# Reordering the opening and the linear-attention tile loop: tokens first, key-value projections before queries, two banks for the linear values

**Profiler page.** One profiled execution on the slowest core, in us unless ns is written; L12 is line 12 of the kernel. 1 busy time (PEld: TensorE's weight loads), 2 busy tenths in 40 slices (PEclk: granted clock), 3 DMA queues, 4 the chain that ended last, 5 costly groups with the idle time before them and its releaser, 6 DMA issues.

```text
span 590.3 us, 11462 instructions; the slowest of 8 cores (589.1 to 590.3 us)
## 1 busy us (share of the span) xinstructions
PE 505.4 (86%) x3794; PEld 376.7 (64%) x3794; DVE 420.1 (71%) x1218; ACT 400.3 (68%) x793; POOL 265.8 (45%) x465
## 2 busy tenths in 40 slices
PE   1967777898998999999899989999998979777776
PEld 0435555666776886878678778777876759452224
DVE  3877835586788779777778867876567785646995
ACT  1575365678667767766885784676588864688873
POOL 1100536168458636726855763673686121107011
PEclk9997989999999999999999999999999998988999
DMA  6303030002000300300020010010074000000000
GB/s 185 143 2 109 2 109 1 2 1 74 35 2 2 108 1 1 108 1 2 25 84 2 1 38 1 0 38 2 1 256 129 18 1 2 1 1 1 1 1 18
DMA packets 5754, 22.20 MB, mean 38 GB/s; under 512 B 1216, under 2 KB 2368, under 8 KB 4288
## 3 DMA queue, kind: packets, MB, share of 16 engines
q1 hardware_dynamic: 4992, 20.59, 10.5%
q10 hardware_dynamic: 704, 0.89, 0.6%
HBM read 21.21 MB, written 0.26 MB: 36 GB/s over the span
## 4 chain that ended last, share of the span: by engine, by line
PE 25%; issue 21%; ACT 19%; DVE 11%; POOL 8%; POOLq 6%; DVEq 5%; ACTq 4%; DMA 2%
PE pS L881 9%; PE pM L881 8%; PE pO L881 5%; POOL kx L471 5%; ACT pT_cross L706 4%; ACT xp L646 4%; DVEq L1422 4%; ACTq L649 3%; DVE bnst_k L1408 2%; ACT stage L612 2%; POOLq L482 2%; POOLq L480 2%; DMA stage<-w_small 2%; ACT nat L584 2%; PE pT L985 2%
## 5 line engine op out<-in xcount | busy, mean ns | idle before, releaser
L881 PE MATMUL pO<-pT_cross,v 128*128 128x256 f32 (+3 forms) x442 | 94.0, 363 | 0.0
L461 POOL TENSOR_SCALAR nat<-nat,minus_n,rstd_n 128x128 f32<-128x128 f32 x184 | 86.8, 489 | 4.1 <-issue 4.1
L881 PEld LDWEIGHTS pO<-pT_cross,v 128*128 128x128 f32 (+1 forms) x442 | 76.9, 192 | 8.0
L881 PE MATMUL pS<-kx,qk 128*128 128x512 f16 (+1 forms) x384 | 70.4, 333 | 7.4 <-POOL kx L471 4.9
L584 ACT ACTIVATE nat<-pM,gsp 128x256 f32<-128x256 f32 x82 | 36.2, 462 | 59.7 <-PE pM L881 57.7
L985 PE MATMUL pT<-ident,xp 128*128 128x128 f32 (+1 forms) x480 | 65.4, 276 | 2.3 <-ACT pT_cross L584 1.8
L646 ACT ACTIVATE xp<-pS,nmx,expscale 128x1601 f32<-128x1601 f32 x32 | 54.0, 1688 | 13.8 <-DVE nmx L1319 13.7
L881 PEld LDWEIGHTS pS<-kx,qk 128*128 128x128 f16 x384 | 34.7, 98 | 43.8 <-POOL kx L471 6.8
L1421 DVE TENSOR_REDUCE mx<-pS 128x1 f32<-128x1601 f32 x32 | 58.1, 1815 | 4.8 <-PE pS L881 4.7
L881 PE MATMUL pM<-w16m,ctx_space 128*128 128x256 f16 (+1 forms) x456 | 58.0, 277 | 3.6 <-ACT stage L612 2.0
L985 PEld LDWEIGHTS pT<-ident,xp 128*128 128x128 f32 (+1 forms) x480 | 55.2, 142 | 4.5 <-issue 2.7
(11 more groups left out here) (300 smaller groups left out, 1111.6 us busy)
## 6 DMA issues: line engine op xcount, KB each, us to landing
wraw<-wg SPq DMA_DIRECT2D x8, 1024.0 KB, 5.1
wraw<-wp SPq DMA_DIRECT2D x8, 512.0 KB, 6.3
nat<-factors SPq DMA_DIRECT2D x1, 2048.0 KB, 9.4
nat<-ctx_t SPq DMA_DIRECT2D x2, 800.5 KB, 7.5
w16m<-wsyn SPq DMA_DIRECT2D x1, 1024.0 KB, 5.1
w16m<-wout SPq DMA_DIRECT2D x1, 1024.0 KB, 8.9
stage<-w_small ACTq DMA_DIRECT2D x1, 512.0 KB, 10.4
wraw<-w_small SPq DMA_DIRECT2D x2, 256.0 KB, 9.1
```

The source lines that it names most:

```text
L461: i = pool.tensor_scalar(rows_[:, r, :], rows_[:, r, :], minus_n[:, r:r + 1], rstd_n[:, r:r + 1], ALU.add, ALU.mult)
L881: i = pe.matmul(o, a, b, start=first and n == 0, stop=last and n == len(pairs) - 1, skip_group_check=lax)
```

**Starting point.**

| what | value |
|---|---|
| time, median of 3 runs (lowest, highest) | 593.97 us (593.61, 594.63) |
| profiled execution: its own time, span | 592.07 us, 590.3 us |
| spans of the 8 cores | 589.1 to 590.3 us |
| mean granted TensorE clock of the cores | 0.977 to 0.985 |
| busy: TensorE, VectorE, ScalarE, GpSimd | 505.4, 420.1, 400.3, 265.8 us |
| first linear features, first attention scores | 34.49 us, 96.02 us |

**Reference program.**

```python
x = x + L0_xattn(_layernorm(x), ctx, ...)      # fp8 attention: self and cross, 8 groups x 2 heads, d = 128
x = x + L0_ffn(_layernorm(x), ...)             # sum of 8 factors
x = x + L1_xattn(_layernorm(x), ctx, ctx, mask, ...)   # linear attention, 16 heads of 16, 64 features
x = x + L1_ffn(_layernorm(x), ...)             # ternary weights, top 10% kept
# inside L0_xattn (x: 256 x 256, ctx: 1601 x 256 per core)
ln_out = _ln(hidden_states, ln_w, ln_b)
q, k, v, qx = [fp8_linear(ln_out, w, in_scale) for ...]      # q, k, qx normalised per head
kx, vx = split(einsum('bsi,oi->bso', cond, w_kv_x))          # kx normalised per head
core, xout = gqa(q, k, v), gqa(qx, kx, vx)                   # softmax attention
# inside L1_xattn, the key side, which does not depend on x
k_prime = relu(einsum('bhnd,fd->bhnf', heads(key, Wk, bk), Wkf)) * mask
kv = einsum('bhnf,bhne->bhfe', k_prime, heads(value, Wv, bv))
k_sum = sum(k_prime, axis=2)
```

**Change tried.** The tokens are normalised twice and turned (transposed) ahead of the key products instead of in their middle, with one warm-up product less and the product for the context's maximum put ahead of the one for the small weights. In the tile loop the context key-value items come from tile 2, and the queries from tile 6; the weights are split in two portions, the key-value part first with a semaphore of its own; the normalising order on GpSimd follows (context keys, then queries), and so does that of the transposes. The linear values alternate between banks `pO` and `pT[1]`, and the sum of squares moves to tile 7 and bank `pO`. Two of three filling products ahead of the loop go. VectorE's pieces in the loop are placed anew.

```diff
-FIRST_ITEMS = {2: [0], 3: [1], 4: [2], 5: [3], 6: [4], 7: [5], 8: [10, 6], 9: [12, 7], 10: [8, 9], 11: [11], 12: [13]}
+FIRST_ITEMS = {2: [3], 3: [4], 4: [5], 5: [6], 6: [0], 7: [1], 8: [2], 9: [7], 10: [8], 11: [9], 12: [13], 13: [10, 12], 14: [11]}
+FIRST_NORMS = {13: 1, 10: 2, 15: 3}
+SUMS_AT = 7
+FIRST_FOR_SELF = 3
+        def values_bank(t):
+            return (pT[1], t_free[1]) if t % 2 else (pO, o_free)
 # GpSimd
+            x_rsqrt()
             x_rsqrt()
             pool.wait_ge(ltop_ready, 1)
             pool.tensor_tensor(lroot[:], ltop[:], root_col[:], ALU.pow).then_inc(lroot_ready, 1)
-            x_rsqrt()
+            normalise(1)
             normalise(0)
+            low_part(0, 13)
             low_part(0, 10)
             low_part(0, 12)
-            normalise(1)
             low_part(0, 11)
             normalise(2)
-            low_part(0, 13)
 # ScalarE, ahead of and between the key blocks
+            act.wait_ge(t_full[0], seen.next(t_full[0]))
+            (xT from pT[0])
+            token_block(0)
+            token_block(1)
             for c in range(4):
...
-                if c == 1:
-                    (xT from pT[0])
-                if c in (1, 3):
-                    token_block(c // 2)
+                if c < 2:
+                    token_block(2 + c)
 # ScalarE, tile loop
-                if t < 2:
-                    for src, scale, hi, lo in weight_parts(0, 0)[5 * t:5 * t + 5]:
+                if t < 3:
+                    for src, scale, hi, lo in [weight_parts(0, 0)[8:], weight_parts(0, 0)[0:4], weight_parts(0, 0)[4:8]][t]:
 # TensorE
             warm_up(1)
+            pe.wait_ge(ctx_top_ready, 1)
+            pe.matmul(pO[:, 0:1], ones[:], wmax[:, 0, 0:1], start=True, stop=True).then_inc(ctx_top_full, 1)
             pe.wait_ge(lsquares_ready, 1)
             pe.matmul(pM[:, 0:2], ones[:], lsquares[:], start=True, stop=True).then_inc(lsquares_full, 1)
             warm_up(1)
-            pe.wait_ge(ctx_top_ready, 1)
-            pe.matmul(pO[:, 0:1], ones[:], wmax[:, 0, 0:1], start=True, stop=True).then_inc(ctx_top_full, 1)
-            warm_up(3)
+            pe.wait_ge(xn_ready, 1)
+            turn_x(xn)
+            warm_up(2)
...
-            stay_busy(3, pT[1][:], t_free[1])
+            stay_busy(1, pT[1][:], t_free[1])
...
+                if n == 3 and G == 0:
+                    pe.wait_ge(kv_made, 1)
-                if t == 5:
-                    sum_squares(1, pT[1][:, 0:3])
-                if t in (2, 4):
-                    pe.wait_ge(xq_ready, t)
+                if t == SUMS_AT:
+                    reuse(o_free)
+                    sum_squares(1, pO[:, 0:3])
+                if t in (6, 8):
+                    pe.wait_ge(xq_ready, t - 4)
 # VectorE
+            def first_low(n):
+                dve.wait_ge(w_hi, n + 1)
+                for src, scale, hi, lo in [weight_parts(0, 0)[8:], weight_parts(0, 0)[0:8]][n]:
+                    dve.scalar_tensor_tensor(out=lo, in0=src, scalar=scale, in1=hi, op0=ALU.mult, op1=ALU.subtract)
+                dve.drain().then_inc([kv_made, w_made][n], 1)
...
-            linear_values(0)
-            fp8_tokens(0)
-            linear_values(1)
-            fp8_tokens(1)
-            split_weights(0, hi_by_scalar=True)
-            linear_values(2)
-            fp8_tokens(2)
-            fp8_tokens(3)
-            linear_values(3)
-            key_scales()
-            for t in range(4, TT):
+            for t in range(TT):
                 linear_values(t)
-                if t == 5:
-                    weight_root(1, pT[1][:, 0:3])
+                if t == 0:
+                    first_low(0)
+                if t in (1, 2, 4, 5):
+                    fp8_tokens({1: 0, 2: 1, 4: 2, 5: 3}[t])
+                if t == 3:
+                    first_low(1)
+                if t == 6:
+                    statistics(1)
+                if t == SUMS_AT:
+                    weight_root(1, pO[:, 0:3])
                     package_scales(1)
+                if t == 8:
+                    key_scales()
+                if t == 9:
                     statistics(0)
-                if 6 <= t < 6 + PIECES:
-                    split_weights(1, t - 6)
-                if t == 9:
-                    statistics(1)
-                if t == 12:
-                    statistics(2)
+                if t >= TT - PIECES + 1:
+                    split_weights(1, t - (TT - PIECES + 1))
+            statistics(2)
+            split_weights(1, PIECES - 1)
```

More of the change, by code:

```diff
@@ L280, in build @@
         lk_ready, lkf_ready, lkf_used, lv_ready = sem("lk_ready"), sem("lkf_ready"), sem("lkf_used"), sem("lv_ready")
-        w_scaled, w_hi, w_made, w_used = sem("w_scaled"), sem("w_hi"), sem("w_made"), sem("w_used")
+        w_scaled, w_hi, w_made, w_used, kv_made = sem("w_scaled"), sem("w_hi"), sem("w_made"), sem("w_used"), sem("kv_made")
         squares_ready, squares_full, wtop_ready = sem("squares_ready"), sem("squares_full"), sem("wtop_ready")
@@ L520, in _ @@
             pool.memset(wmax[:], 0.0)
+            pool.memset(lv[:, :, :, LD:VW], 1.0)
             pool.drain().then_inc(pool_ok, 1)
+            x_rsqrt()
             x_rsqrt()
@@ L736, in _ @@
                 i.then_inc(ctx_hi, 1)
+            act.wait_ge(t_full[0], seen.next(t_full[0]))
+            for k in range(KC):
+                i = act.activation(xT[:, k, :], pT[0][:, k * S:k * S + S], ACT.Identity, bias=col["ln_b"][:, k:k + 1],
+                                   scale=col["ln_w"][:, k:k + 1])
+            i.then_inc(t_free[0], 1)
+            act.drain()
+            token_block(0)
+            token_block(1)
             act.wait_ge(lscale_ready, 1)
@@ L763, in _ @@
                     act.drain().then_inc(lkf_ready, 1)
-                if t < 2:
-                    if t == 0:
-                        act.wait_ge(w_scaled, 1)
-                    for src, scale, hi, lo in weight_parts(0, 0)[5 * t:5 * t + 5]:
+                if t == 0:
+                    act.wait_ge(w_scaled, 1)
+                if t < 3:
+                    for src, scale, hi, lo in [weight_parts(0, 0)[8:], weight_parts(0, 0)[0:4], weight_parts(0, 0)[4:8]][t]:
                         i = copy(hi, src, scale)
-                    if t == 1:
+                    if t != 1:
                         i.then_inc(w_hi, 1)
-                        token_block(2)
-                        token_block(3)
-                if t == 8:
+                if t == 12:
                     act.wait_ge(ln16_ready, 1)
@@ L778, in _ @@
                     weight_squares(1, [[0], [1, 2]][t - 3])
-                if t in (8, 9):
-                    weight_squares(2, [[0], [1, 2]][t - 8])
+                if t in (9, 10):
+                    weight_squares(2, [[0], [1, 2]][t - 9])
             for U in range(STEPS - 1):
@@ L900, in item @@
                     pe.wait_ge(w_made, G + 1)
+                if n == 3 and G == 0:
+                    pe.wait_ge(kv_made, 1)
                 if n in (10, 13, 15):
-                    pe.wait_ge(norm_ready, 3 * G + {10: 1, 13: 2, 15: 3}[n])
+                    pe.wait_ge(norm_ready, 3 * G + (FIRST_NORMS if G == 0 else {10: 1, 13: 2, 15: 3})[n])
                 bank, free = item_bank(slot, n)
@@ L943, in scores @@
                 if u == 0:
-                    pe.wait_ge(lo_made, 7 * G + FOR_SELF)
+                    pe.wait_ge(lo_made, 7 * G + (FOR_SELF if G else FIRST_FOR_SELF))
                 if u == 1:
@@ L1145, in _ @@
                 i.then_inc(s_full, 1)
-                if c == 1:
-                    pe.wait_ge(xn_ready, seen.next(xn_ready))
-                    turn_x(xn)
             pe.wait_ge(bd_in, 16 * 8)
@@ L1167, in features @@
                 i.then_inc(f_full, 1)
-                reuse(o_free)
-                i = product(pO[0:m, 0:H], [ab for k in range(KC) for ab in three(
+                bank, free = values_bank(t)
+                reuse(free)
+                i = product(bank[0:m, 0:H], [ab for k in range(KC) for ab in three(
                     [ctx16[:, a, k, t * P:t * P + m] for a in range(2)], [small16[:, a, 1, k, :] for a in range(2)])])
@@ L1343, in weight_root @@
                 ts(wtop[:], sums, TINY, ALU.max).then_inc(wtop_ready, 1)
-                dve.drain()
+                if p == 1:
+                    dve.drain().then_inc(o_free, 1)
+                else:
+                    dve.drain()
                 ts(wroot[:].bitcast(U32), wtop[:].bitcast(U32), 1, ALU.logical_shift_right)
@@ L1383, in package_scales, with split_weights @@
                 dve.drain()
-            def split_weights(p, piece=None, hi_by_scalar=False):
+            def first_low(n):
[3 more added lines that the diff above has]
+                dve.drain().then_inc([kv_made, w_made][n], 1)
+            def split_weights(p, piece=None):
                 parts = weight_parts(p % 2, p)
@@ L1389, in split_weights @@
                     parts = parts[piece::PIECES]
```

(59 more changed lines are left out.)

**Predicted.** The first 96 us of every core were taken as bound by a chain through TensorE with few gaps; 12.8 + 4 - 3.5 - 1.5 = about 12 us off, 11 expected: 583.0 us, 8 in 10 between 578.5 and 588.5.

**After the run.** The edit saved 1.6% of the run time.

The changed kernel takes 585.5 us (median of 4 runs, 584.68 to 586.24) beside 594.3 us for the kernel before on the same chip: a ratio of 0.9839, 95% interval 0.9809 to 0.9869, so 9.6 us less (7.8 to 11.4; the two medians differ by 8.8 us, inside that interval). All ratios here are of executions in which no die ran over 1% longer at a lower granted clock; these are two of four in the runs with one value bank and with filled gaps, ten of eleven with the changed opening alone and eight of eleven with the old waits filled. Profiled execution after: span 583.9 us on the slowest core, 576.1 us on the fastest. Before, the eight spans lay between 589.1 and 590.3 us.

A forecast was written before the change was run, and what follows sets the result against it.

The forecast's parts named there:

- The opening: Ahead of the tiles: fewer filling products, earlier context maximum and moved token work start the first features some 4 us earlier.
- The two waits and the half clock behind them: Tile loop: TensorE's waits of 5.1 and 3.7 us, plus about 1.7 and 2.3 us lost to reduced clock, 12.8 us removed.
- transposes at the end: End of tile loop: first scores wait for the query transposes' low halves, through GpSimd and ScalarE, together about 2.5 us added.
- The charge for VectorE's four quantisations: Tile loop: VectorE gets four token quantisations in consecutive tiles; 1 to 2 us left for that, 1.5 in the sum.
- The step that priced the clock: Tile loop: reduced clock after the two waits, about 1.7 us and 2.3 us lost, counted within the 12.8 us.
- Normalising the last key tiles: End of the tile loop: normalising the last key tiles slips by about 1 us, an added cost.
- the saving reach the end whole: After the first scores: nothing later starts before them, so what is saved in the first 96 us reaches the end nearly whole.
- The fork on the other side: Tiles 1 to 5 and end transposes: TensorE idles, half clock returns, waits only moved; about 596 us; slower given 0.03.

**Why the forecast of 583.0 us came near, and where its sum was wrong.**

The main cause of the 9.6 us is the new arrangement inside the tile loop (the 13 tiles of the linear attention, with the items of the first attention among them): the order of the items, with the weights' low halves in two portions and the other engines' pieces placed to match. These parts were not measured apart. With context key-value items first and the queries from tile 6, TensorE's wait of 5.1 us for the low halves of the weights is gone and that of 3.7 us for the normalised queries is 1.5 us; its idle time in the loop went from 15.7 to 6.2 us, and the loop from 62.9 to 50.8 us. With the new loop behind the old opening the kernel took 586.98 us, a ratio of 0.9877 with the loop at 51.1 us; with only the new opening it took 591.34 us, a ratio of 0.9954 with the loop still at 63.2 us.

Point by point:

- **The opening was to give 4 us.** It gave 3.3 us up to the first features, and 2.7 us in the time when done alone. Direction and cause held: the filling products take 1.11 us for 2.82, and the token work is ahead. The size was too high by 0.7 us. The start now varies from core to core, 30.0 to 32.3 us where it was 34.3 to 34.7; but with the old opening and two waits filled behind it, it varied from 33.3 to 35.7, so the spread can't be put down to the new opening.
- **The two waits and the half clock behind them were to give 12.8 us, less 2.5 for transposes at the end and 1.5 for VectorE, so 8.8 in the loop.** The loop gave 12.1 us. By one core before and one after (63.0 and 50.7 us for the loop), the clock gave 2.8 us for the 4.0 forecast, and the waits 9.5 us for the 4.8 forecast (5.1 + 3.7, less 2.5 and 1.5). The charge for VectorE's four quantisations was a wrong term: no wait for the linear values of 0.3 us or more is left in tiles 1 to 5. The late transposes cost the 2.5 us charged, but not where it was said: 1.5 and 1.0 us are waited among them, and the first scores wait only 0.35 us for their low halves. And the sum left out two waits for ScalarE of 2.0 and 1.2 us in the old loop, which are gone too.
- **The step that priced the clock was wrong in kind.** The forecast added 1.7 and 2.3 us of half clock to the waits as if each paid by itself. With the old kernel's two waits filled by idle products, the time did not change (ratio 1.0011) and the loop took 1.0 us less, though on one core whose half-clock time in the loop went from 13.7 to 3.4 us TensorE's own work shrank by 3.1 us: waits for VectorE and ScalarE took 2 us of it back, and on four of eight cores the clock fell at later places instead. In the changed loop and the stretch behind it, where the long waits are gone, filling the gaps took all of the half clock away (10.2 to 13.7 us per core) and gave 2.5 us. That suggests, and doesn't show, that the clock pays only where waits don't hide it. The Trainium skill's page "TensorE: Matmul & The Clock Gate" (in its table of terms) puts the penalty at about the throttled time times (1 - K/N), where K/N is the granted clock, one half here; for the 10.2 us of half clock that the fillings removed on that core it would be an estimate of 5.1 us. The trace bears out 3.1 us of TensorE's work and 1.1 us of that core's loop, and the measurement decides.
- **Normalising the last key tiles was to slip by 1 us.** The stretch from the first maxima of scores to those of the next step grew from 11.5 to 14.3 us, 2.8 us. The slip itself was sized right: up to the transposes of the last key tiles the stretch took 4.0 us for 2.9. The other 1.7 us come behind these transposes, 10.3 us for 8.6, and are a term that the sum had at nothing: half clock on products that had run at 1.00 (10.83 us busy for 8.07 in the whole stretch, with the same idle time). The forecast named it only for its other side. Filling TensorE's gaps brought the clock to 1.00 and the stretch to 12.8 us; taking the statistics and the normalising earlier brought it to 11.1 us, and to 11.1 to 11.7 us on the four cores that kept their 10.2 us of half clock. Counted with the tile loop ahead of it, which the clock reaches too, filling the gaps gave 2.5 us, and normalising earlier about 3 us on those four cores, so clock and wait are of like size here.
- **Behind that, the forecast had the saving reach the end whole.** It did up to group 7 (333.9 us for 334.1). In group 7, the last of the eight head groups, it lost 1.7 us on every core, and on the two slowest cores 4 us more in the last stretch (113.9 and 113.8 us for a median of 109.9). Both go with half clock at places where the work is unchanged: 3.4 us of it in group 7 on every core, where there was none before, and 6.8 us that begin 13 us ahead of the end on those two cores and on no other. Medians of the cores fell by 10.8 us, 589.7 to 578.9, but the metric is the slowest core: it lay 4 to 5 us above the median in each of the four executions of the changed kernel, and 0.4 to 4.1 us, mostly under 2.5, in 24 of the kernel before.

So the direction and the cause were foreseen, and that the net of 11 us was close to 9.6 is in part luck, as errors cancelled: 3.3 us too little in the loop, and 0.7 + 1.8 + 1.7 us too much elsewhere, with a slowest core further from the median on top.

The fork on the other side, that the waits would only be moved and the time be 596 us, came true for the half clock alone. Most of the half-clock time ahead of the second step remained, 10.2 us on five cores and 13.7 us on three for 13.7 us on all, yet the waits were gone and the time fell.

The change follows what the Trainium skill's page "Perfetto Trace Analysis" advises under "Optimization Strategy": find the gaps on the engine, name the semaphore that ends each, and make that dependency start sooner. The trace agrees as far as the two large gaps go: the 5.1 us one closed when a smaller part of the weights got a semaphore of its own and stood first, and the 3.7 us one fell to 1.5 us when the queries had more tiles of lead.

What stays open: why the half clock falls in group 7 and near the end on some cores. What it costs in group 7 is seen in all 64 core traces of the eight kernels: 37.3 to 37.4 us on the 29 without half clock there, 38.7 to 39.1 us on the 35 with 3.4 us of it. It was observed, not made or removed by itself. Open too is how much of the loop's gain belongs to the order of the items, to the weights in two portions and to the places of VectorE's pieces.

**What to carry to other kernels.**

Price a wait and the slow clock behind it apart, and ask for the second which engine would pace the stretch if TensorE were quick: here 3.1 us of TensorE's work bought 1.0 us of the loop and nothing of the time. When work is pushed to the end of a phase, follow what else was queued behind it in the same order (here the last keys' statistics and normalising), as that stretch lost 2.8 us, which one reordering gave back. Look at every core: the slowest sets the time, and here it took back about 1 us of what the median had gained.

**What the runs showed of the hardware.**

The granted clock can differ for the same work after the same idle time. These windows are group 7 from the same instruction on, before and after, both core 0:

```profile
448.00:453.00 5.00, 3.56 (x27) 2.25 (x25) 3.17 (x11) 4.66 (x12) 2.83 (x5) 1.00 0.13 39
453.00:458.00 5.00, 3.20 (x19) 2.80 (x17) 4.16 (x4) 3.62 (x4) 1.91 (x2) 1.00 0.93 315
458.00:463.00 5.00, 4.37 (x27) 3.15 (x28) 2.90 (x8) 3.54 (x5) 0.00 (x0) 1.00 0.17 70
```

```profile
436.00:441.00 5.00, 3.56 (x27) 2.26 (x26) 3.19 (x11) 4.66 (x12) 2.83 (x5) 1.00 0.14 33
441.00:446.00 5.00, 3.18 (x19) 2.78 (x17) 4.15 (x4) 3.63 (x4) 1.90 (x2) 1.00 0.96 374
446.00:451.00 5.00, 4.39 (x20) 2.85 (x21) 2.24 (x6) 3.41 (x5) 0.00 (x0) 0.69 0.05 18
```

In the first two windows of each, TensorE is busy 3.56 and 3.20 us before, and 3.56 and 3.18 us after. Then the clock is 1.00 in one and 0.69 in the other, and fewer products fit (20 for 27). The Trainium skill calls the clock's release "run-variable" ("TensorE: Matmul & The Clock Gate", Part 1), dependent on the phase at which the work lands; that this also holds for its fall is what these two traces suggest, and no run here set the phase on purpose. A change that moves work by 12 us can therefore win or lose some microseconds in places it doesn't touch, here 1.7 us in group 7.
